# Graph attention: the z sum placed before the next exponential, and one access over two PSUM banks for keys and for values

## The chip, the core and the metric

One core of one Trainium2 chip runs the program. The metric is the device time of one execution in microseconds; smaller is better.

## What is computed

Two graph layers run on 50000 nodes with 96 features and 12500 edges, sorted by destination: three rounds of a gated graph network, then one layer of attention with 8 heads of 12 features. The change lies in the attention, so only that layer is shown; `src` and `dst` are the two ends of each edge.

```python
h = relu(layernorm(x))
Q_h, K_h, V_h = h @ Wq + bq, h @ Wk + bk, h @ Wv + bv     # by heads
E = edge_attr @ We + be
score = K_h[src] * Q_h[dst] / sqrt(12) * E
score = exp(clip(score.sum(-1), -5.0, 5.0))
msg = V_h[src] * score
wV = segment_sum(msg, dst)
Z = segment_sum(score, dst)
x = x + wV / (Z + 1e-06)
```

## The kernel before

The program is a row of phases with a barrier between them. The last phase is the attention. It walks over the edges in 33 units (`EDGE_UNITS`) of three tiles (`J`) of 128 edges, one edge to a partition. Each engine has its own hand-written order of steps, and semaphores join them.

The phase has two parts. The first walks backwards over the edges and makes `q_all`, the query of every edge's destination times the edge's own features. The second, in which the change lies, walks forward; for unit u it does the following.

- ScalarE normalises the gathered source rows (`norm_sources`, L1346, three instructions), TensorE turns them (`turn_sources`, L1274), ScalarE copies the turned tile out of PSUM (`sources_out`, L1371), and TensorE multiplies by the weights of keys and values (`project`, L1297) into one of two buffers `projs`, each two PSUM banks wide. A tile's result has 192 columns, 96 keys and 96 values; tiles 0 and 1 lie side by side in the first bank, tile 2 in the second.
- VectorE (DVE) multiplies keys by queries (`key_by_query`, L1436), sums over each head (`scores`, L1441) and clips (L1444). ScalarE takes the exponential (`weigh`, L1393) into the last eight columns of `msg`, and DVE multiplies the values by it (`messages`, L1452).
- TensorE turns `msg` so that edges run along the free axis (`sum_edges`, L1306), DVE adds up the edges of one destination with a scan (`carry`, L1462), and TensorE turns the sums back into the one bank `back` (`turn_back`, L1313).
- ScalarE reads the eight weight sums of every tile from `back` and adds 1e-6 (`z_of`, L1388); DVE inverts them (`mix_up`: L1468), multiplies (L1470) and adds the node's own row (L1475), into `dst_h`.
- GpSimd (POOL) scatters the finished rows to `out` by indirect DMAs, one for each tile, three for each unit (L1261), after a wait on `mixed` at a unit's first tile. Ahead of that it ends the gathers of source rows (L684) and waits until all have landed.

DVE's order in unit u is `carry(u-1)`, `messages(u)`, `key_by_query(u+1)`, `scores(u+1)`, `mix_up(u-1)`; in the earlier units the statistics of source rows (L1421) follow, and after unit 8 the moments of the second half of them. ScalarE's order is the one that the change touches:

```python
weigh(0)
for u in range(EDGE_UNITS):
    if u + 1 < EDGE_UNITS:
        weigh(u + 1)
    if u:
        z_of(u - 1)
    if u + 3 < EDGE_UNITS:
        sources_out(u + 3)
    if u + NORM_RING < EDGE_UNITS:
        norm_sources(u + NORM_RING)
z_of(EDGE_UNITS - 1)
```

Of the kernel before, what the change touches and what calls it, by code (L numbers as in the profile page):

```python
# [25 lines left out]
C = 96  # L26
ROUNDS = 3
HEADS = 8
HEAD_DIM = C // HEADS
P = 128  # L30
J = 3
# [66 lines left out]
def build(nc, x, src_col, dst_col, dst_next_col, dst_tile, dst_tile_before, src_tab, rank_tab,  # L98
# [24 lines left out]
    with ExitStack() as ctx:  # L123
# [1041 lines left out]
        with phase() as st:  # L1165
# [27 lines left out]
                return bank[:, 0:J * cols].rearrange("p (j c) -> p j c", j=J)  # L1193

            KV = 2 * C
            TILES_OF_BANK = (slice(0, 2), slice(2, J))

            def of_bank(u, b, first):

                tiles = (2, J - 2)[b]  # L1200
                return projs[u % 2][:, b, 0:tiles * KV].rearrange("p (j c) -> p j c", j=tiles)[:, :, first:first + C]

            in_loaded = [sem(f"att_in_loaded{k}", st) for k in range(RING)]
            back_loaded = [sem(f"att_back_loaded{k}", st) for k in range(BACK_RING)]
# [61 lines left out]
            @block.tensor  # L1266
            def _(pe):
                pe.wait_ge(ones_ready, 1)

                def turn_sources(u):  # L1270
                    pe.wait_ge(s_normed, u + 1)
                    wait(pe, s_t_ready, u)
                    for j in range(J):
                        last = nc.tensor.transpose(turn[0:C, P * j:P * (j + 1)], hs[u % NORM_RING][:, j, :], ident[:])  # L1274
                    last.then_inc(s_turned, 1)

                def turn_destinations(n):

                    pe.wait_ge(d_normed, n + 1)
                    wait(pe, scanned_back, n - 1)  # L1280
                    for j in range(J):
                        last = nc.tensor.transpose((turn, sums)[n % 2][0:C, P * j:P * (j + 1)], hd[n % NORM_RING][:, j, :], ident[:])  # L1282
                    last.then_inc(d_turned, 1)

                def project_query(n):
                    pe.wait_ge(scanned_back, n + 1)
                    wait(pe, q_copied, n - 1)
                    for j in range(J):
                        last = nc.tensor.matmul(projs[n % 2][:, 0, C * j:C * (j + 1)], hd_t[n % 2][:, P * j:P * (j + 1)], w_q_sb[:], start=True, stop=True)  # L1289
                    last.then_inc(q_projected, 1)  # L1290

                def project(u, tiles=range(J)):
                    if tiles[0] == 0:
                        pe.wait_ge(s_t_ready, u + 1)
                        wait(pe, msg_ready, u - 1)
                    for j in tiles:
                        last = nc.tensor.matmul(projs[u % 2][:, j // 2, KV * (j % 2):KV * (j % 2 + 1)], hs_t[u % 2][:, P * j:P * (j + 1)], w_kv_sb[:],  # L1297
                                                start=True, stop=True)
                    if j == J - 1:
                        last.then_inc(projected, 1)  # L1300

                def sum_edges(u):
                    pe.wait_ge(msg_ready, u + 1)
                    wait(pe, carried, u)
                    for j in range(J):
                        last = nc.tensor.transpose(sums[0:M_COLS, P * j:P * (j + 1)], msg[u % 2][:, j, :], ident[:])  # L1306
                    last.then_inc(summed, 1)

                def turn_back(u):
                    pe.wait_ge(carried, u + 1)  # L1310
                    wait(pe, mix_done, u)
                    for j in range(J):
                        last = nc.tensor.transpose(back[:, M_COLS * j:M_COLS * (j + 1)], sum_t[u % 2][:, P * j:P * (j + 1)],  # L1313
                                                   ident[0:M_COLS, 0:M_COLS])
                    last.then_inc(back_done, 1)

                for n in range(2):
                    turn_destinations(n)
                for n in range(EDGE_UNITS):
                    project_query(n)  # L1320
                    if n + 2 < EDGE_UNITS:
                        turn_destinations(n + 2)
                pe.wait_ge(q_copied, EDGE_UNITS)
                for u in range(2):
                    turn_sources(u)
                    project(u)
                turn_sources(2)
                for u in range(EDGE_UNITS):
                    if u:
                        turn_back(u - 1)  # L1330
                    sum_edges(u)
                    if u + 2 < EDGE_UNITS:
                        project(u + 2)
                    if u + 3 < EDGE_UNITS:
                        turn_sources(u + 3)
                turn_back(EDGE_UNITS - 1)

            @block.scalar
            def _(act):
# [54 lines left out]

                weigh(0)
                for u in range(EDGE_UNITS):
                    if u + 1 < EDGE_UNITS:
                        weigh(u + 1)
                    if u:
                        z_of(u - 1)  # L1400
                    if u + 3 < EDGE_UNITS:
                        sources_out(u + 3)
                    if u + NORM_RING < EDGE_UNITS:
                        norm_sources(u + NORM_RING)
# [3 lines left out]
            def _(dve):  # L1408
# [22 lines left out]

                def key_by_query(u):
                    dve.wait_ge(projected, u + 1)
                    queries = q_all[:, u * J:(u + 1) * J, :]
                    for b, tiles in enumerate(TILES_OF_BANK):
                        nc.vector.tensor_tensor(kq[u % 2][:, tiles], of_bank(u, b, 0), queries[:, tiles], ALU.mult).then_inc(kq_done, 1)  # L1436

                def scores(u):
                    dve.wait_ge(kq_done, 2 * (u + 1))
                    wait(dve, weights_ready, u - 1)  # L1440
                    nc.vector.reduce_sum(score[u % 2][:], kq[u % 2][:].rearrange("p j (h d) -> p j h d", h=HEADS), axis=AXX  # L1441
                                         ).then_inc(score_summed, 1)
                    dve.wait_ge(score_summed, u + 1)
                    nc.vector.tensor_scalar(score[u % 2][:], score[u % 2][:], 5.0, -5.0, ALU.min, ALU.max).then_inc(clipped, 1)  # L1444

                def messages(u):
                    dve.wait_ge(weights_ready, u + 1)
                    wait(dve, summed, u - 1)
                    for b, tiles in enumerate(TILES_OF_BANK):
                        mine = msg[u % 2][:, tiles]  # L1450
                        weights = mine[:, :, C:M_COLS].unsqueeze(3).to_broadcast([P, (2, J - 2)[b], HEADS, HEAD_DIM])
                        last = nc.vector.tensor_tensor(mine[:, :, 0:C].rearrange("p j (h d) -> p j h d", h=HEADS),  # L1452
                                                       of_bank(u, b, C).rearrange("p j (h d) -> p j h d", h=HEADS), weights, ALU.mult)
                    last.then_inc(msg_ready, 1)

                def carry(u):

# [148 lines left out]
```

## Time and profile before

| | us |
|---|---|
| median of three runs | 1581.63 |
| the three runs | 1580.16 to 1584.31 |
| the profiled execution, its time | 1589.7 |
| its span in the profile | 1588.0 |
| DVE busy in the span | 1338.5 (84%) |
| PE busy in the span | 1380.0 (87%) |
| POOL busy in the span | 736.6 (46%) |

All rows of the profile are from the one profiled execution, with times in microseconds from the start of its span. PE is TensorE's matmul, PEld its weight load, DVE is VectorE, ACT is ScalarE, POOL is GpSimd, SP is SyncE. "L1462" is line 1462 of the kernel. In a timeline the second number is the duration, and the bracket tells how long the engine was idle before the instruction and what ended that; where no bracket stands, it was not. "issue" is idle time in which the engine waited for nothing that the profile shows. "x3" merges three instructions of one kind in a row. The granted clock is TensorE's, as a share of 2.4 GHz; its two levels, 1.2 and 2.4 GHz, read 0.5 and 1. The forward part of the attention lies from about 1418 us to the end.

### The profile page before, as it was taken

How to read it: one execution, taken by the hardware profiler on the slowest of the kernel's cores; microseconds unless marked ns; L12 is line 12 of the kernel's file. 1: busy time of each engine (PE TensorE's matmuls, PEld its weight loads, DVE VectorE, ACT ScalarE, POOL GpSimd, SP SyncE). 2: the span in 40 equal slices, each digit the busy share in tenths (PEclk: the TensorE clock that was granted, in tenths of full speed). 3: DMA queues.
4: the chain of work that ended last, by engine and by line, in shares of the span. 5: the costliest groups of instructions: out<-in, count | busy, mean ns of one | idle time of the engine just before them, and what ended most of it. 6: DMA issues, size and time to landing. Idle time of an engine off the chain costs nothing. (4 is left out here: it accounts for less than half of the span.)

```text
span 1588.0 us, 26452 instructions
## 1 busy us (share of the span) xinstructions
PE 1380.0 (87%) x6450; PEld 1039.7 (65%) x6450; DVE 1338.5 (84%) x3198; ACT 921.5 (58%) x1996; POOL 736.6 (46%) x735
## 2 busy tenths in 40 slices
PE   3988699999899999999999999999989954855763
PEld 1444477776677777777777777777767743844652
DVE  4778699999878799999978798989978868868884
ACT  1222599999888767777733376666643322743441
POOL 6776177775200047740000038777720006777665
PEclk9865799999999999999999999999999985566776
DMA  6997499999722266664543389999994315631220
GB/s 183 312 304 236 122 250 260 257 255 251 192 59 83 78 183 201 202 188 163 182 132 123 117 260 320 327 327 323 327 263 121 105 53 133 179 85 50 69 61 24
DMA packets 158760, 292.34 MB, mean 184 GB/s; under 512 B 26635, under 2 KB 51463, under 8 KB 158669
## 3 DMA queue, kind: packets, MB, share of 16 engines
q1 hardware_dynamic: 111187, 214.16, 40.6%
q0 software_dynamic: 38016, 66.89, 21.2%
q10 hardware_dynamic: 9466, 10.27, 2.2%
q8 instruction: 35, 0.57, 0.2%
q14 instruction: 56, 0.46, 0.1%
HBM read 171.18 MB, written 121.02 MB: 184 GB/s over the span
## 5 line engine op out<-in xcount | busy, mean ns | idle before, releaser
L875 PE MATMUL gates<-w_h,h_t 97*128 97x288 f32 x2952 | 841.7, 410 | 8.3 <-DVE n L1039 7.0
L875 PEld LDWEIGHTS gates<-w_h,h_t 97*128 97x128 f32 x2952 | 523.0, 190 | 126.6 <-DVE n L1039 17.5
L941 ACT ACTIVATE rz<-gates 128x576 f32<-128x576 f32 x492 | 317.6, 645 | 290.3 <-PE gates L879 176.6
L184 POOL DMA_INDIRECT src_h<-h_table,src_row x198 | 215.4, 1088 | 402.4 <-issue 402.1
L1039 DVE TENSOR_TENSOR n<-gates,rz 128x288 f32<-128x288 f32 x492 | 222.6, 453 | 114.2 <-ACT rz L941 89.7
L889 ACT ACTIVATE h_t<-turn 96x384 f32<-96x384 f32 x492 | 234.5, 477 | 9.5 <-PE turn L844 9.3
L896 ACT ACTIVATE n<-n 128x576 f32<-128x576 f32 (+1 forms) x249 | 168.1, 675 | 49.9 <-DVE n L1054 47.0
L879 PE MATMUL gates<-w_f,agg_t 97*128 97x288 f32 x594 | 193.7, 408 | 0.0
L844 PE MATMUL turn<-ident,rows_a 128*96 128x128 f32 x1083 | 178.8, 273 | 14.6 <-issue 13.1
L1074 DVE TENSOR_TENSOR diff<-rz,diff 128x576 f32<-128x576 f32 (+1 forms) x249 | 184.5, 741 | 0.0
L844 PEld LDWEIGHTS turn<-ident,rows_a 128*96 128x96 f32 x1083 | 126.3, 126 | 87.0 <-issue 37.9
L684 POOL DMA_INDIRECT src_h<-out,src_row x99 | 94.7, 957 | 146.8 <-issue 140.8
L1054 DVE TENSOR_TENSOR n<-aside,n 128x576 f32<-128x576 f32 x189 | 141.6, 749 | 0.0
L879 PEld LDWEIGHTS gates<-w_f,agg_t 97*128 97x128 f32 x594 | 113.5, 191 | 31.9
L184 POOL DMA_INDIRECT dst_h<-in_x,dst_safe x99 | 107.3, 1084 | 46.5 <-issue 28.2
L1067 DVE TENSOR_TENSOR diff<-rows_a,n 128x576 f32<-128x576 f32 (+1 forms) x166 | 123.3, 743 | 5.5 <-DMA out<-diff 5.1
L1261 POOL DMA_INDIRECT out<-dst_h,scatter_idx x99 | 97.3, 983 | 43.6 <-issue 35.1
L813 POOL DMA_DIRECT2D h_table<-diff x66 | 63.8, 967 | 111.5 <-DVE diff L1074 79.5
L193 POOL DMA_INDIRECT src_h<-in_x,src_idx x99 | 93.7, 946 | 35.3 <-issue 29.6
L487 DVE BATCH_NORM_STATS2 x_stats<-x_rows 128x6 f32<-128x96 f32 x393 | 71.8, 245 | 29.5 <-DMA x_rows<-in_x 29.1
L1030 DVE TENSOR_TENSOR_SCAN agg_t<-run_marks,agg_t,aside 96x384 f32<-96x384 f32 x96 | 96.3, 1003 | 0.0
L910 ACT ACTIVATE rows_b<-rows_a,x_moment 128x96 f32<-128x96 f32 x197 | 83.0, 456 | 13.0 <-DMA rows_a<-in_x 13.0
(170 smaller groups left out, 1675.3 us busy)
## 6 DMA issues: line engine op xcount, KB each, us to landing
h_table<-n SPq DMA_DIRECT2D x162, 288.0 KB, 3.0
rows_a<-h_table SPq DMA_DIRECT2D x162, 288.0 KB
x_rows<-in_x SPq DMA_DIRECT2D x65, 288.0 KB
rows_a<-in_x SPq DMA_DIRECT2D x65, 288.0 KB
h_table<-diff POOLq DMA_DIRECT2D x65, 288.0 KB, 5.9
rows_b<-in_x SPq DMA_DIRECT2D x65, 288.0 KB
out<-n SPq DMA_DIRECT2D x65, 288.0 KB, 7.1
out<-diff POOLq DMA_DIRECT2D x65, 288.0 KB, 7.3
```

What stands on the lines that cost most here:

```text
L184: nc.gpsimd.indirect_dma_start(dest[:, t], None, table, bass.IndirectOffsetOnAxis(ap=idx[:, t:t + 1], axis=0)).then_inc(done, 16)
L844: last = nc.tensor.transpose(turn[0:C, P * j:P * (j + 1)], state_of(s)[:, s.slot(k), j, :], ident[:])
L875: last = nc.tensor.matmul(gates[par][:, j, 0:G3], h_t[par][:, P * j:P * (j + 1)], w_h[:], start=True, stop=True)
L879: last = nc.tensor.matmul(gates[par][:, j, C:C + G3], agg_t[k % 2][:, P * j:P * (j + 1)], s.weight[:], start=False, stop=True, skip_group_ ...
L889: nc.scalar.activation(h_t[(s.first + k) % 2][0:C, :], turn[0:C, 0:U], ACTF.Relu if s.norm else ACTF.Copy).then_inc(h_t_ready, 1)
L896: nc.scalar.activation(pair_of(n, s, k, w), pair_of(n, s, k, w), ACTF.Tanh).then_inc(n_ready, w)
L941: nc.scalar.activation(rz[:, s.slot(k)], gates[(s.first + k) % 2][:, :, C:G3], ACTF.Sigmoid).then_inc(rz_ready, 1)
L1039: nc.vector.tensor_tensor(n[:, slot], gates[(s.first + k) % 2][:, :, 0:C], rz[:, slot, :, 0:C], ALU.mult).then_inc(mul_done, 1)
L1054: nc.vector.tensor_tensor(pre, aside[:, 0:G3].unsqueeze(1).to_broadcast([P, w, G3]), pre, ALU.add).then_inc(pre_ready, w)
L1067: nc.vector.tensor_tensor(out_, h_, n_, ALU.subtract).then_inc(diff_done, w)
L1074: nc.vector.tensor_tensor(d, rz[:, slot:slot + w, :, C:2 * C], d, ALU.mult).then_inc(zdiff_done, w)
L1261: nc.gpsimd.indirect_dma_start(out, bass.IndirectOffsetOnAxis(ap=scatter_idx[:, t:t + 1], axis=0), dst_h[:, t], None, bounds_check=N_NODES ...
```

## The change

ScalarE's two steps `weigh(u + 1)` and `z_of(u - 1)` change places. The projection writes its three tiles 256 columns apart, so that tiles 0 and 1 start at columns 0 and 256 of the first bank and tile 2 at column 0 of the second; since a bank has 512 columns, all three lie at one step, and DVE reads the keys of three tiles, and later the values, in one access each.

```diff
--- before.py
+++ after.py
@@ -1193,12 +1193,11 @@
                 return bank[:, 0:J * cols].rearrange("p (j c) -> p j c", j=J)
 
             KV = 2 * C
-            TILES_OF_BANK = (slice(0, 2), slice(2, J))
-
-            def of_bank(u, b, first):
-
-                tiles = (2, J - 2)[b]
-                return projs[u % 2][:, b, 0:tiles * KV].rearrange("p (j c) -> p j c", j=tiles)[:, :, first:first + C]
+            KV_STEP = 256
+
+            def keys_or_values(u, first):
+
+                return projs[u % 2][:].rearrange("p b f -> p (b f)")[:, 0:J * KV_STEP].rearrange("p (j f) -> p j f", f=KV_STEP)[:, :, first:first + C]
 
             in_loaded = [sem(f"att_in_loaded{k}", st) for k in range(RING)]
             back_loaded = [sem(f"att_back_loaded{k}", st) for k in range(BACK_RING)]
@@ -1294,7 +1293,7 @@
                         pe.wait_ge(s_t_ready, u + 1)
                         wait(pe, msg_ready, u - 1)
                     for j in tiles:
-                        last = nc.tensor.matmul(projs[u % 2][:, j // 2, KV * (j % 2):KV * (j % 2 + 1)], hs_t[u % 2][:, P * j:P * (j + 1)], w_kv_sb[:],
+                        last = nc.tensor.matmul(projs[u % 2][:, j // 2, KV_STEP * (j % 2):KV_STEP * (j % 2) + KV], hs_t[u % 2][:, P * j:P * (j + 1)], w_kv_sb[:],
                                                 start=True, stop=True)
                     if j == J - 1:
                         last.then_inc(projected, 1)
@@ -1394,10 +1393,10 @@
 
                 weigh(0)
                 for u in range(EDGE_UNITS):
+                    if u:
+                        z_of(u - 1)
                     if u + 1 < EDGE_UNITS:
                         weigh(u + 1)
-                    if u:
-                        z_of(u - 1)
                     if u + 3 < EDGE_UNITS:
                         sources_out(u + 3)
                     if u + NORM_RING < EDGE_UNITS:
@@ -1431,12 +1430,10 @@
 
                 def key_by_query(u):
                     dve.wait_ge(projected, u + 1)
-                    queries = q_all[:, u * J:(u + 1) * J, :]
-                    for b, tiles in enumerate(TILES_OF_BANK):
-                        nc.vector.tensor_tensor(kq[u % 2][:, tiles], of_bank(u, b, 0), queries[:, tiles], ALU.mult).then_inc(kq_done, 1)
+                    nc.vector.tensor_tensor(kq[u % 2][:], keys_or_values(u, 0), q_all[:, u * J:(u + 1) * J, :], ALU.mult).then_inc(kq_done, 1)
 
                 def scores(u):
-                    dve.wait_ge(kq_done, 2 * (u + 1))
+                    dve.wait_ge(kq_done, u + 1)
                     wait(dve, weights_ready, u - 1)
                     nc.vector.reduce_sum(score[u % 2][:], kq[u % 2][:].rearrange("p j (h d) -> p j h d", h=HEADS), axis=AXX
                                          ).then_inc(score_summed, 1)
@@ -1446,12 +1443,10 @@
                 def messages(u):
                     dve.wait_ge(weights_ready, u + 1)
                     wait(dve, summed, u - 1)
-                    for b, tiles in enumerate(TILES_OF_BANK):
-                        mine = msg[u % 2][:, tiles]
-                        weights = mine[:, :, C:M_COLS].unsqueeze(3).to_broadcast([P, (2, J - 2)[b], HEADS, HEAD_DIM])
-                        last = nc.vector.tensor_tensor(mine[:, :, 0:C].rearrange("p j (h d) -> p j h d", h=HEADS),
-                                                       of_bank(u, b, C).rearrange("p j (h d) -> p j h d", h=HEADS), weights, ALU.mult)
-                    last.then_inc(msg_ready, 1)
+                    mine = msg[u % 2]
+                    weights = mine[:, :, C:M_COLS].unsqueeze(3).to_broadcast([P, J, HEADS, HEAD_DIM])
+                    nc.vector.tensor_tensor(mine[:, :, 0:C].rearrange("p j (h d) -> p j h d", h=HEADS),
+                                            keys_or_values(u, C).rearrange("p j (h d) -> p j h d", h=HEADS), weights, ALU.mult).then_inc(msg_ready, 1)
 
                 def carry(u):
 
```

On ScalarE the sum `att_z_inv` moves ahead of the exponential `att_msg`. These are its rows from the first four units' norms on, before; `att_hs` are the normalised sources, `att_hs_t` their turned copy:

```order
L1346 ACTIVATE att_hs<-src_h,att_src_moment 128x96 x12
L1371 COPY att_hs_t<-att_turn 96x384 x3
L1393 ACT_TABLE_LOAD
L1393 ACTIVATE att_msg<-att_score 128x3x8 x2
L1371 COPY att_hs_t<-att_turn 96x384
L1346 ACTIVATE att_hs<-src_h,att_src_moment 128x96 x3
L1393 ACTIVATE att_msg<-att_score 128x3x8
L1388 ACTIVATE att_z_inv<-att_back,att_small 128x24
L1371 COPY att_hs_t<-att_turn 96x384
```

and with the change:

```order
L1345 ACTIVATE att_hs<-src_h,att_src_moment 128x96 x12
L1370 COPY att_hs_t<-att_turn 96x384 x3
L1392 ACT_TABLE_LOAD
L1392 ACTIVATE att_msg<-att_score 128x3x8 x2
L1370 COPY att_hs_t<-att_turn 96x384
L1345 ACTIVATE att_hs<-src_h,att_src_moment 128x96 x3
L1387 ACTIVATE att_z_inv<-att_back,att_small 128x24
L1392 ACTIVATE att_msg<-att_score 128x3x8
L1370 COPY att_hs_t<-att_turn 96x384
```

The z sum (L1388 before, L1387 now) and the exponential (L1393, now L1392) have changed places in this and every later unit; the table load stands once, at the same place, and nothing else has moved.

On DVE one unit near the end of the loop, before, from the products (`att_msg`) to the next carry scan (`att_sum_t`):

```order
L1452 TENSOR_TENSOR att_msg<-att_proj,att_msg 128x2x96
L1452 TENSOR_TENSOR att_msg<-att_proj,att_msg 128x96
L1436 TENSOR_TENSOR att_kq<-att_proj,att_q_all 128x192
L1436 TENSOR_TENSOR att_kq<-att_proj,att_q_all 128x96
L1441 TENSOR_REDUCE att_score<-att_kq 128x24
L1444 TENSOR_SCALAR att_score<-att_score 128x24
L1468 RECIPROCAL att_z_inv<-att_z_inv 128x24
L1470 TENSOR_TENSOR att_mix<-att_back,att_z_inv 128x288
L1475 TENSOR_TENSOR dst_h<-dst_h,att_mix 128x288
L1462 SCALAR_TENSOR_TENSOR att_sum_t<-att_goes_on,att_sum_t,att_sums 104x384
```

and with the change:

```order
L1448 TENSOR_TENSOR att_msg<-att_proj,att_msg 128x3x96
L1433 TENSOR_TENSOR att_kq<-att_proj,att_q_all 128x288
L1438 TENSOR_REDUCE att_score<-att_kq 128x24
L1441 TENSOR_SCALAR att_score<-att_score 128x24
L1463 RECIPROCAL att_z_inv<-att_z_inv 128x24
L1465 TENSOR_TENSOR att_mix<-att_back,att_z_inv 128x288
L1470 TENSOR_TENSOR dst_h<-dst_h,att_mix 128x288
L1457 SCALAR_TENSOR_TENSOR att_sum_t<-att_goes_on,att_sum_t,att_sums 104x384
```

Two products of values by weights have become one over three tiles, and two products of keys by queries one of 288 columns; the order of the rest is the same.

## Rows read from the trace of the kernel before

**Rows 1.** Chain that ended last, by line, window from 1560 us; shares of that window.
```profile
by line: POOL out L1261 32.1%; issue 24.6%; POOLq L1261 0.5%
```

**Rows 2.** Line L1261: duration in ns (min/median/max), first and last start.
```profile
L1261 POOL DMA_INDIRECT out<-dst_h,scatter_idx x99: 977/982/1022, 1439.1 to 1575.6; - x99
```

**Rows 3.** POOL's timeline: start us, us, instruction, [idle before <-releaser].
```profile
1439.07 1.02 POOL L1261 DMA_INDIRECT out<-dst_h,scatter_idx  x1 [3.36 <-DMA src_h<-out,src_row]
...
1468.73 0.98 POOL L1261 DMA_INDIRECT out<-dst_h,scatter_idx  x1 [0.31 <-issue]
1472.46 0.98 POOL L1261 DMA_INDIRECT out<-dst_h,scatter_idx  x1 [2.75 <-DVE dst_h L1475]
...
1575.59 0.98 POOL L1261 DMA_INDIRECT out<-dst_h,scatter_idx  x1 [0.30 <-issue]
```

**Rows 4.** Timeline of one unit of the later half, same columns, three engines and POOL.
```profile
1504.86 1.18 ACT L1346 ACTIVATE att_hs<-src_h,att_src_moment 128x96 f32<-128x96 f32 x3
...
1505.28 1.01 DVE L1462 TENSOR_TENSOR_SCAN att_sum_t<-att_goes_on,att_sum_t,att_sums 104x384 f32<-104x384 f32 x1
...
1506.21 0.49 DVE L1452 TENSOR_TENSOR att_msg<-att_proj,att_msg 128x192 f32<-128x192 f32 x2
...
1506.35 0.49 PE L1313 MATMUL att_back<-ident,att_sum_t 104*128 104x104 f32 x3 [1.96 <-DVE att_sum_t L1462]
1506.62 0.51 DVE L1436 TENSOR_TENSOR att_kq<-att_proj,att_q_all 128x192 f32<-128x192 f32 x2
...
1507.16 0.45 DVE L1441 TENSOR_REDUCE att_score<-att_kq 128x24 f32<-128x288 f32 x1
...
1507.65 0.18 DVE L1444 TENSOR_SCALAR att_score<-att_score 128x24 f32<-128x24 f32 x1
...
1507.99 0.26 ACT L1388 ACTIVATE att_z_inv<-att_back,att_small 128x24 f32<-128x24 f32 x1
...
1508.29 0.30 DVE L1468 RECIPROCAL att_z_inv<-att_z_inv 128x24 f32<-128x24 f32 x1 [0.46 <-ACT att_z_inv L1388]
...
1509.12 0.46 DVE L1475 TENSOR_TENSOR dst_h<-dst_h,att_mix 128x288 f32<-128x288 f32 x1
1509.50 1.01 DVE L1462 TENSOR_TENSOR_SCAN att_sum_t<-att_goes_on,att_sum_t,att_sums 104x384 f32<-104x384 f32 x1
1510.38 0.98 POOL L1261 DMA_INDIRECT out<-dst_h,scatter_idx  x1 [0.66 <-issue]
```

**Rows 5.** Groups of instructions: busy us, mean ns | idle before <-releaser.
```profile
L1468 DVE RECIPROCAL att_z_inv<-att_z_inv 128x24 f32<-128x24 f32 x33 | 10.0, 303 | 16.6 <-ACT att_z_inv L1388 16.6
```

**Rows 6.** DVE's timeline, two reciprocals of the earlier half, one unit apart.
```profile
1434.92 0.30 DVE L1468 RECIPROCAL att_z_inv<-att_z_inv 128x24 f32<-128x24 f32 x1 [0.46 <-ACT att_z_inv L1388]
...
1440.09 0.30 DVE L1468 RECIPROCAL att_z_inv<-att_z_inv 128x24 f32<-128x24 f32 x1 [0.46 <-ACT att_z_inv L1388]
```

**Rows 7.** Timeline of one unit at the low clock, columns as in rows 3.
```profile
1472.51 0.49 DVE L1452 TENSOR_TENSOR att_msg<-att_proj,att_msg 128x192 f32<-128x192 f32 x2
...
1475.78 0.85 PE L1274 MATMUL att_turn<-ident,att_hs 128*96 128x128 f32 x3
...
1476.72 0.47 ACT L1371 COPY att_hs_t<-att_turn 96x384 f32<-96x384 f32 x1 [2.16 <-PE att_turn L1274]
...
1477.10 1.18 ACT L1346 ACTIVATE att_hs<-src_h,att_src_moment 128x96 f32<-128x96 f32 x3
...
1478.17 0.18 DVE L1444 TENSOR_SCALAR att_score<-att_score 128x24 f32<-128x24 f32 x1
```

**Rows 8.** Groups of DVE instructions by shape, from 1418 us on.
```profile
L1470 DVE TENSOR_TENSOR att_mix<-att_back,att_z_inv 128x288 f32<-128x288 f32 x33 | 15.1, 458 | 1.1
...
L1436 DVE TENSOR_TENSOR att_kq<-att_proj,att_q_all 128x192 f32<-128x192 f32 x32 | 11.1, 346 | 0.0
```

**Rows 9.** Windows: PE, PEld, DVE, ACT, POOL busy, granted clock, DMA share, GB/s.
```profile
1469.00:1565.00 96.00, 68.98 (x332) 57.44 (x330) 82.20 (x228) 40.65 (x127) 65.55 (x67) 0.73 0.20 60
1572.00:1588.00 16.00, 0.00 (x0) 0.00 (x0) 0.00 (x0) 0.00 (x0) 3.66 (x4) 0.50 0.03 10
```

## Prediction

> **What bounds the kernel now.** The change touches only the last phase, so I read the end first. The chain that ended last, cut to the window from 1560 us, holds POOL's scatter (L1261) and gaps called "issue", no arithmetic [rows 1]: the end is 99 scatters, one after another on one engine. The view of line L1261 shows what they cost: 977 to 1022 ns each, hardly any spread [rows 2]. POOL's own timeline shows how closely they follow each other [rows 3]. From 1439.07 to 1468.73 twenty-three start-to-start steps take 29.66 us, 1.290 us a step; here POOL is late, the units it writes have long been mixed, and it runs at its own pace. At 1472.46 it stands still 2.75 us until DVE's `dst_h` add (L1475), and from then on it is DVE that sets the pace.
>
> The timeline of one later unit shows how [rows 4]. DVE goes from carry scan (L1462) at 1505.28 to the next at 1509.50, 4.22 us a unit. POOL needs only 3 x 1.290 = 3.87 us of it: the add ends at 1509.58, the scatter starts at 1510.38, 0.80 us later, after an idle time of 0.66 us instead of the usual 0.30. Inside DVE's 4.22 us there is one hole: the clip (L1444) ends at 1507.83, the reciprocal (L1468) starts at 1508.29, idle 0.46 us, released by ScalarE's z sum (L1388). That sum ran at 1507.99, although PE's `att_back`, its input, had ended at 1506.84 and ScalarE's norms at 1506.04. It stood behind the exponential, which needs the clip. The groups of lines say that this happens in every unit: 33 reciprocals, 16.6 us of idle, all by L1388 [rows 5]. Earlier units have the same hole at a longer step, 5.17 us, because source statistics lie in them [rows 6].
>
> **The change part by part.**
>
> *The z sum ahead of the exponential.* No instruction is added; two change places on ScalarE. z then runs once `att_back` and the norms are done, beside DVE's products, and the reciprocal can follow the clip at once: 0.46 us a unit, to 0.54 if it starts 0.08 us before the clip's end, as the scan at 1509.50 does behind the add [rows 4]. I take 0.46. Behind the earlier z now waits the exponential, and behind that the copy and norms of later sources. The exponential loses at most z's 0.26 us and costs nothing: `messages`, which needs it, stands on DVE behind reciprocal, mix, add and carry scan, 2.1 us after the reciprocal's start. The copy waits for PE's turn anyway, 2.16 us even at the low clock [rows 7]. If that cover were gone, 0.26 us a unit would come back. The table is loaded once, as before.
>
> What is late next is the clock's doing. Where PE's clock is low, PE's sums, projection and turn take longer [rows 7]: products done at 1473.00, turn ended 1476.63, norms ended 1478.28, 5.28 us after the products. z of that unit then ends 0.26 us later, 0.04 us passes to DVE, and from a reciprocal to the end of the next but one products is 1.21 + 0.93 + 0.46 = 2.60 us [rows 4]. That loop spans two units: 5.28 + 0.26 + 0.04 + 2.60 = 8.18, so 4.09 us a unit. In this state only 0.13 of the 0.46 us comes back after unit 8; before it, the 5.17 us step hides the loop.
>
> *One access in place of two.* Keys by queries: 128x192 and 128x96 start at 1506.62, and the reduction that waits for both starts 0.54 us on. A product of 288 elements out of PSUM exists already, the mix: 458 ns [rows 8], starting 0.49 us before its dependent. Saved: 0.05. Messages: 0.41 us to the next start now; 0.38 as the 458 ns add is followed [rows 4]. Saved: 0.03. Together 0.08 us a unit. No row shows one access over two banks. If the second bank cost nothing, that is the price; if it doubled the element time, with (458 - 346) / 96 = 1.17 ns an element [rows 8], each access would be 0.34 us longer, 0.67 us a unit, more than all that is saved. I take the first, since the mix is nearest: same element count, three tiles at a step, from PSUM. PE's six projection matmuls a unit write the same number of columns elsewhere: nothing.
>
> *The sum.* DVE's unit becomes 5.17 - 0.54 = 4.63 us up to unit 8, then 3.68 us at the high clock and 4.09 at the low one. Over 1469 to 1565 the granted clock is 0.73 [rows 9], so 0.46 of the time is at 2.4 GHz and 0.54 at 1.2, and the mean step 0.46 x 3.68 + 0.54 x 4.09 = 3.90 us. Before, DVE was 2.75 - 0.30 = 2.45 us late at unit 8. Eight steps at 0.54 us bring it 4.32 us forward: 1.87 us early. In the 22 steps to unit 30 it loses 22 x (3.90 - 3.87) = 0.7 us of this lead. So POOL never waits again, and its scatters are the bound: the 99th starts at 1439.07 + 98 x 1.290 = 1565.5 in place of 1575.59, 10.1 us earlier. The start of the first scatter stays, since it waits for gathers that the change does not touch, and the 11.4 us behind the last scatter stay too. The profiled execution takes 1589.7 us, span 1588.0; it would become 1579.6, span 1577.9. The runs' median is 8.1 us below it; I take the same 10.1 us off it: **1571.5 us**, 0.64% less. About 0.3% (4.7 us) is what a measurement of this kernel can tell from no change.
>
> **The rivals.**
> 1. *The low clock stays on in the second half.* For it: at 0.73 the clock is low half of the time already. Against: for the other half it is high. Then the step is 4.09 us, 22 x 0.22 = 4.8 us are lost against a lead of 1.87, POOL ends 3.0 us later than forecast: gain 7.1, 1574.5 us.
> 2. *The second bank costs double, or z stays late.* With doubled element time a unit gets 0.67 - 0.54 = 0.13 us longer, 33 x 0.13 = 4.3 us; with z as late as now only the 0.08 us of the joined accesses remain, 33 x 0.08 = 2.6 us gained. That the sum doesn't get ahead would be the change not doing what it says; against it is the idle ScalarE from 1506.04 [rows 4]. Time: 1579.0 to 1585.9 us, and within 0.3% of the time before.
> 3. *POOL's scatters are held while DVE's add of two SBUF tiles runs* (L1475, 0.46 us), once DVE is never idle beside them. One hold in a unit makes POOL's unit 3.87 + 0.46 = 4.33 us; 33 of them from 1439.07 end at 1582.0 in place of 1576.57: 5.4 us slower, 1587.0 us. The point from which it decides is 0.35 us of hold in a unit (4.22 - 3.87). Against: every unit has this add already, and the longest of 99 scatters is 1022 ns [rows 2]; and with DVE idle, after 1572 us, a scatter takes 0.98 us [rows 3, 9], as in the dense stretch. The Trainium skill, "SBUF — State Buffer", section "SBUF: two separate sides", has a rule that speaks for this rival: a DVE instruction with two SBUF inputs and a GpSimd instruction that reads SBUF exclude each other for the whole instruction. By that rule alone a scatter would now and then be as much longer as the add; this trace does not show it, 1022 ns at most.
> 4. *POOL paces itself faster without the recorder.* The runs are 8.1 us below the profile, so some of the profiled times may be the recorder's. Then DVE is the bound, 4.3 + 22 x 0.54 = 16.2 us earlier at unit 30 if the clock is high throughout: 1565.4 us.
>
> **How the numbers follow.** Forecast (POOL's pace) 0.63; rival 1 0.15; rival 2 0.12; rival 3 0.04; rival 4 0.06. The range takes in the forecast, rival 1, run-to-run spread (the three runs lie within 4.2 us), and a part of rival 4 below and of a partly late z above: 1567 to 1577. Faster by over 0.3%: forecast, rivals 1 and 4, 0.84, less 0.02 for a gain that falls short: 0.82. Within 0.3%: rival 2 and those: 0.14. Slower: rival 3: 0.04.
>
> **What would show it.** Right: the reciprocal's idle time by z falls from 16.6 us to under 6; products and keys appear 33 times each at about 0.46 us; the 99 scatters run with 0.30 us between nearly all; the last scatter starts near 1565 us; DVE's last add lies several microseconds earlier than that. Rival 1 shows as idle of about 0.3 us at the reciprocal under the low clock and gaps of 0.66 us on POOL after unit 20; rival 2 as accesses near 0.8 us, or 0.46 us of idle still there; rival 3 as scatters of 1.4 us. The prediction is wrong if the last scatter starts after 1571 us, or if it starts near 1565 and the time does not follow.

## The result, and the profile after

Over 20 runs each the changed kernel took 1579.1 us at the median (1575.83 to 1583.28), the kernel before 1584.06 (1580.03 to 1588.38): a ratio of 0.9969, with a 95% interval of 0.9959 to 0.9978. That is 5 us, half of the 10.1 that were forecast, and the time lies outside the range. The profiled execution took 1575.83 us, its span is 1574.1. The ratios further below leave out two executions, of 1851.8 and 2060.5 us, with a granted clock of 0.72 and 0.65.

Three steps came as the prediction describes them. First DVE's unit; the timeline of one, at the high clock, from carry scan to carry scan:

```profile
1492.25 1.01 DVE L1457 TENSOR_TENSOR_SCAN att_sum_t<-att_goes_on,att_sum_t,att_sums 104x384 f32<-104x384 f32 x1
1493.18 0.43 DVE L1448 TENSOR_TENSOR att_msg<-att_proj,att_msg 128x288 f32<-128x288 f32 x1
1493.53 0.45 DVE L1433 TENSOR_TENSOR att_kq<-att_proj,att_q_all 128x288 f32<-128x288 f32 x1
1494.01 0.45 DVE L1438 TENSOR_REDUCE att_score<-att_kq 128x24 f32<-128x288 f32 x1
1494.49 0.18 DVE L1441 TENSOR_SCALAR att_score<-att_score 128x24 f32<-128x24 f32 x1
1494.58 0.29 DVE L1463 RECIPROCAL att_z_inv<-att_z_inv 128x24 f32<-128x24 f32 x1
1494.91 0.46 DVE L1465 TENSOR_TENSOR att_mix<-att_back,att_z_inv 128x288 f32<-128x288 f32 x1
1495.40 0.46 DVE L1470 TENSOR_TENSOR dst_h<-dst_h,att_mix 128x288 f32<-128x288 f32 x1
1495.78 1.01 DVE L1457 TENSOR_TENSOR_SCAN att_sum_t<-att_goes_on,att_sum_t,att_sums 104x384 f32<-104x384 f32 x1
```

The unit takes 1495.78 - 1492.25 = 3.53 us, against 4.22 [rows 4]. The reciprocal follows 0.09 us behind the start of the clip, where it was 0.64. The products start 0.35 us ahead of their follower and the keys 0.48 us, in place of 0.41 and 0.54. The groups of the same lines:

```profile
L1433 DVE TENSOR_TENSOR att_kq<-att_proj,att_q_all 128x288 f32<-128x288 f32 x33 | 14.8, 447 | 7.2 <-PE att_proj L1296 7.2
...
L1448 DVE TENSOR_TENSOR att_msg<-att_proj,att_msg 128x288 f32<-128x288 f32 x33 | 14.3, 432 | 5.0 <-ACT att_msg L1392 5.0
...
L1463 DVE RECIPROCAL att_z_inv<-att_z_inv 128x24 f32<-128x24 f32 x33 | 9.8, 297 | 3.5 <-ACT att_z_inv L1387 3.5
```

One access over two banks costs 447 and 432 ns, no more than the mix out of one bank [rows 8]. The reciprocals wait for z 3.5 us in four places, where it was 16.6 us in all 33 [rows 5].

Second POOL: its scatters run from one end to the other at their own pace. Line L1260 and its idle times, and four scatters of its timeline:

```profile
L1260 POOL DMA_INDIRECT out<-dst_h,scatter_idx x99: 977/982/1267, 1434.6 to 1561.7; - x99
...
  issue: 27.4, 90
  DMA src_h<-out,src_row: 3.4, 1
  DVE dst_h L1470: 2.4, 8
```

```profile
1434.58 1.02 POOL L1260 DMA_INDIRECT out<-dst_h,scatter_idx  x1 [3.39 <-DMA src_h<-out,src_row]
...
1494.16 0.98 POOL L1260 DMA_INDIRECT out<-dst_h,scatter_idx  x1 [0.30 <-issue]
1495.45 1.27 POOL L1260 DMA_INDIRECT out<-dst_h,scatter_idx  x1 [0.30 <-issue]
...
1561.72 0.98 POOL L1260 DMA_INDIRECT out<-dst_h,scatter_idx  x1 [0.31 <-issue]
```

The last one starts 127.1 us after the first, where it was 136.5 [rows 3]. DVE's last reciprocal starts at 1540.3 us, more than 21 us ahead of that. Third, POOL does not wait for DVE any more. The chain that ended last names only POOL and the landing of its own gathers from 1300 to 1425 us, the window in which the attention begins (by line), and only POOL again from 1524 us to its last scatter:

```profile
by line: POOL src_h L684 68.4%; issue 22.5%; DMA src_h<-out,src_row 2.0%; POOLq L1256 0.0%; POOLq L145 0.0%
```

Most of the stretch between is put down to DVE there, and that has to be read with care. The view crosses over to DVE at this scatter, the first of the 24th unit:

```profile
1509.52 0.46 DVE L1470 TENSOR_TENSOR dst_h<-dst_h,att_mix 128x288 f32<-128x288 f32 x1
...
1523.70 0.46 DVE L1470 TENSOR_TENSOR dst_h<-dst_h,att_mix 128x288 f32<-128x288 f32 x1
...
1524.37 0.98 POOL L1260 DMA_INDIRECT out<-dst_h,scatter_idx  x1 [0.30 <-DVE dst_h L1470]
```

The add at 1523.70, which the view names, is that of the 28th unit. The 24th unit's own add started at 1509.52, so the scatter starts 14.4 us after the end of the add that it needs. All eight scatters with this releaser were idle for the usual 0.30 us, and no unit's first scatter comes less than 8.9 us after the end of its own add: none of them waited. So from the attention's start on, the changed kernel is a row of 96 gathers and 99 scatters on POOL, and the profile shows a gain of 9.4 us between first and last scatter. The runs show 5. The experiments ask where the rest is.

### The profile page after: what moved, and what is told of

The parts are those of the page before. It is cut to its first block and busy times, and to the rows that moved or that the text cites. A ratio compares the mean times of both kernels' runs of the same rounds, so it can differ in the third digit from the quotient of the medians.

```text
span 1574.1 us, 26386 instructions
## 1 busy us (share of the span) xinstructions
PE 1350.0 (86%) x6450; PEld 1011.0 (64%) x6450; DVE 1330.0 (84%) x3132; ACT 923.0 (59%) x1996; POOL 738.4 (47%) x735
## 5 line engine op out<-in xcount | busy, mean ns | idle before, releaser
L1039 DVE TENSOR_TENSOR n<-gates,rz 128x288 f32<-128x288 f32 x492 | 228.7, 465 | 107.5 <-ACT rz L941 86.8
L889 ACT ACTIVATE h_t<-turn 96x384 f32<-96x384 f32 x492 | 234.5, 477 | 10.2 <-PE turn L844 10.1
L1067 DVE TENSOR_TENSOR diff<-rows_a,n 128x576 f32<-128x576 f32 (+1 forms) x166 | 123.4, 743 | 9.5 <-DMA out<-diff 9.3
L1260 POOL DMA_INDIRECT out<-dst_h,scatter_idx x99 | 98.3, 993 | 33.2 <-issue 27.4
L813 POOL DMA_DIRECT2D out<-diff x66 | 65.1, 986 | 54.4 <-DMA out<-n 42.3
```

The source lines that it names most:

```text
L889: nc.scalar.activation(h_t[(s.first + k) % 2][0:C, :], turn[0:C, 0:U], ACTF.Relu if s.norm else ACTF.Copy).then_inc(h_t_ready, 1)
L1039: nc.vector.tensor_tensor(n[:, slot], gates[(s.first + k) % 2][:, :, 0:C], rz[:, slot, :, 0:C], ALU.mult).then_inc(mul_done, 1)
L1260: nc.gpsimd.indirect_dma_start(out, bass.IndirectOffsetOnAxis(ap=scatter_idx[:, t:t + 1], axis=0), dst_h[:, t], None, bounds_check=N_NODES ...
```

## The experiments

The quantity that settles it is not in the total: stages ahead of the attention move its start, marked by DVE's first memset of the phase, from 1308.3 to 1314.9 us in these profiles, whichever kernel it is. So all times here count from that memset. The first forward reciprocal (L1468 before, L1463 after) marks where DVE's forward part gets going, that is, how long the backward part took. "Long" is the number of scatters of over 1.05 us; ratios are to the kernel before, with 95% intervals.

| profile | first forward reciprocal | last reciprocal | first scatter | last scatter | long | ratio |
|---|---|---|---|---|---|---|
| before (the one shown) | 110.0 | 255.5 | 124.6 | 261.1 | 0 | |
| before_again | 106.4 | 252.1 | 125.3 | 257.7 | 1 | 0.9994 (0.9982 to 1.0006) |
| before_3 | 105.0 | 251.4 | 125.1 | 257.0 | 0 | |
| before_4 | 105.5 | 251.7 | 125.3 | 257.2 | 1 | |
| before_5 | 104.5 | 251.0 | 125.6 | 256.6 | 1 | |
| warm_before | 103.1 | 249.8 | 125.5 | 255.4 | 1 | 0.9983 (0.9968 to 0.9999) |
| the change | 105.3 | 231.2 | 125.5 | 252.6 | 3 | 0.9969 (0.9959 to 0.9978) |
| after_again | 110.5 | 236.5 | 124.4 | 252.7 | 8 | 0.9981 (0.9969 to 0.9993) |
| z_only | 104.2 | 234.5 | 125.2 | 252.8 | 7 | 0.9967 (0.9954 to 0.9980) |
| joined_only | 104.9 | 246.6 | 125.1 | 256.4 | 23 | 0.9987 (0.9976 to 0.9998) |
| joined_mix_psum | 107.8 | 249.8 | 125.9 | 255.4 | 0 | 0.9983 (0.9967 to 0.9999) |
| warm_after | 102.5 | 228.5 | 126.4 | 255.1 | 9 | 0.9989 (0.9975 to 1.0004) |
| third_scatter | 105.4 | 230.9 | 125.6 | 233.0 | 0 | 0.9840 (0.9810 to 0.9869) |
| tiles98 | 104.7 | 230.3 | 123.4 | 250.0 | 7 | 0.9951 (0.9936 to 0.9966) |
| after_mix_psum | 105.5 | 231.7 | 125.3 | 251.5 | 0 | 0.9959 (0.9945 to 0.9973) |
| tiles98_mix_psum | 104.9 | 231.0 | 123.0 | 247.9 | 0 | 0.9938 (0.9921 to 0.9955) |

**The kernel before, four times more.** No edit.

> The kernel before, unchanged, to see how far its attention phase varies between executions. Theory A (the attention before ends when DVE lets it, so its length depends on when TensorE's clock rises in the backward part; the execution profiled first was a late case): from the phase's first memset to the last scatter's start it took 1261.1 us minus 1000, that is 261.1 us, there; here it is shorter, 254 to 261 us, if the clock rises earlier than at 1389 us, and POOL's waits for DVE shrink with it. Rival B (the attention before always takes 261 us, and what the change gains there is lost elsewhere): 261 us again, within 1 us, with POOL's waits the same. Time: 1584 us, ratio 1.000 within 0.002 by both.

> The kernel before once more, for its attention phase. Theory A: from the first memset to the last scatter's start it takes the first forward reciprocal's time plus 151.3 us (151.1 and 151.3 in the two profiles so far), with that reciprocal anywhere from 104 to 111 us after the memset, later where TensorE's clock rises later in the backward part; the middle of several executions is near 257 us, since the medians of before and of the change lie 4 to 5 us apart and the change's phase takes 252.6. Rival B: 261 us.

> As the run ahead of it: by theory A the first forward reciprocal 104 to 111 us after the memset, the last scatter 151.3 us behind it; by rival B 261 us.

> As the two runs ahead of it: by theory A the first forward reciprocal 104 to 111 us after the memset, the last scatter 151.3 us behind it; by rival B 261 us.

The last scatter came at 257.7, 257.0, 257.2 and 256.6 us, 151.3 to 152.1 us behind the first forward reciprocal. The execution on which the prediction rests, with 261.1, stands apart; the mean of the other four is 257.1. Rival B's 261 us did not come again. What differs is when TensorE's clock rises in the backward part. The first profile of before, four projections of queries late in that part (start us, duration, and idle before it where there was some):

```profile
1384.94 1.43 PE L1289 MATMUL att_proj<-w_q_sb,att_hd_t 97*128 97x96 f32 x6
...
1386.81 1.43 PE L1289 MATMUL att_proj<-w_q_sb,att_hd_t 97*128 97x96 f32 x6
...
1389.98 0.91 PE L1289 MATMUL att_proj<-w_q_sb,att_hd_t 97*128 97x96 f32 x6
...
1391.74 0.91 PE L1289 MATMUL att_proj<-w_q_sb,att_hd_t 97*128 97x96 f32 x6 [0.52 <-DVE att_hd_t L1499]
```

The same in the changed kernel's profile, in which this code is untouched:

```profile
1353.39 1.43 PE L1288 MATMUL att_proj<-w_q_sb,att_hd_t 97*128 97x96 f32 x6
...
1355.26 1.43 PE L1288 MATMUL att_proj<-w_q_sb,att_hd_t 97*128 97x96 f32 x6
...
1360.19 0.91 PE L1288 MATMUL att_proj<-w_q_sb,att_hd_t 97*128 97x96 f32 x6 [0.52 <-DVE att_hd_t L1494]
...
1366.24 0.91 PE L1288 MATMUL att_proj<-w_q_sb,att_hd_t 97*128 97x96 f32 x6 [0.51 <-DVE att_hd_t L1494]
```

At the low clock (granted 0.50 from 1315 to 1388 us in the first profile, from 1310 to 1357 us in the second) six matmuls take 1.43 us and a step 1.87, without idle time between; at the high one (0.97 from 1389 to 1400 us, 0.92 from 1358 to 1395 us) 0.91 us, and four steps (1360.19 to 1366.24) 1.51 us each, with TensorE waiting for DVE. In the profile that the prediction used, the clock rose only near 1389 us, 74 us after the memset; in the other it rose near 1358, 49 us after it. The 13 or so low steps that the first has more cost 0.36 us each, some 4.7 us, and the first forward reciprocal stands at 110.0 and 105.3. The profiles of before among themselves say the same: 17 steps of 1.87 us in the first one, 7, 4, 5 and 1 in the other four, and the first reciprocal comes the earlier the fewer they are.

**The changed kernel once more.** No edit.

> The changed kernel, unchanged. Theory A: its attention is POOL's row of 96 gathers and 99 scatters from start to end, so from the first memset to the last scatter's start it takes 252.6 us again, within 1 us, whatever the clock does; ratio 0.997. Rival B: it varies by several us, as other stages do, and is longer here than 252.6; ratio 0.994 or less in some executions.

Here the backward part was long too, the first reciprocal stood at 110.5, later than in any profile of before, and the last scatter still came at 252.7. A backward part as late as this cost the kernel before some 4 us and the changed kernel nothing. That the two profiles agree to 0.1 us is in part chance: the first scatter came 1.1 us earlier, and from first to last it took 1.2 us longer, with 8 long scatters in place of 3. And little more lateness would have shown. POOL and DVE come nearest at the tenth unit:

```profile
1467.09 0.46 DVE L1470 TENSOR_TENSOR dst_h<-dst_h,att_mix 128x288 f32<-128x288 f32 x1
...
1469.99 0.98 POOL L1260 DMA_INDIRECT out<-dst_h,scatter_idx  x1 [0.30 <-issue]
```

The scatter starts 2.45 us after its add's end, where 0.80 us would be a wait [rows 4]: DVE was 1.65 us ahead. The prediction had forecast 1.87 for an execution with such a backward part. The ratio, 0.9981, is nearer to 1 than 0.997, and its interval overlaps the first one.

**The two halves of the change.** `z_only` is the kernel before with this alone:

```diff
+                    if u:
+                        z_of(u - 1)
                     if u + 1 < EDGE_UNITS:
                         weigh(u + 1)
-                    if u:
-                        z_of(u - 1)
```

`joined_only` is the change without it.

> Only the exchange of z and exponential on ScalarE, the accesses left in two. Theory A: DVE gains 0.46 to 0.54 us a unit, enough to run ahead of POOL, so POOL's pace gives the whole gain: ratio 0.997, 252.6 us within 1 us in the attention, scatters 0.30 us apart. If the two parts add up instead (rival C), it gives some three quarters of the change's gain, ratio 0.998, and POOL waits for DVE in the second half.

> Only the joined accesses (keys and values 256 columns apart), the exponential left ahead of z. In the profile of the change the products start 0.35 and the reduction 0.48 us behind their forerunners in place of 0.41 and 0.54, so 0.12 us a unit, 4 us over 33 units, where DVE sets the pace. Theory A: DVE stays the bound but comes 4 us nearer to POOL's pace: ratio 0.9975 to 0.9985 and gaps of 0.66 us on POOL in the later half. Rival C (the parts add up): 0.999, a quarter of the change's gain. The reciprocal's idle time stays near 16.6 us by both.

`z_only` gives all of the gain: 252.8 us and 0.9967, so the two parts do not add up. The joined accesses shorten DVE's run from first to last reciprocal from 145.5 to 146.5 us in the profiles of before to 141.7, by the 4 us expected, and yet the last scatter came at 256.4. The expected gaps of 0.66 us on POOL did not come either. DVE's last reciprocal was 9.8 us ahead of the last scatter, where it is 5.6 in all profiles of before, so POOL was not waiting for DVE at the end. Its timeline shows what did; two adds into `dst_h`, the scatters beside them, and the scan:

```profile
1471.44 0.46 DVE L1470 TENSOR_TENSOR dst_h<-dst_h,att_mix 128x288 f32<-128x288 f32 x1
...
1471.55 1.20 POOL L1260 DMA_INDIRECT out<-dst_h,scatter_idx  x1 [0.30 <-issue]
1471.82 1.01 DVE L1457 TENSOR_TENSOR_SCAN att_sum_t<-att_goes_on,att_sum_t,att_sums 104x384 f32<-104x384 f32 x1
...
1475.52 0.46 DVE L1470 TENSOR_TENSOR dst_h<-dst_h,att_mix 128x288 f32<-128x288 f32 x1
...
1475.63 1.20 POOL L1260 DMA_INDIRECT out<-dst_h,scatter_idx  x1 [0.30 <-issue]
```

POOL does not wait for a semaphore there, the gaps are 0.30 us. But 23 scatters, one to a unit from the seventh to the 29th, are long. Most start 0.11 us after the add has started and take 1.20 us in place of 0.98 (all of them 1.08 to 1.25). Three scatters to a unit then take 3 x 1.287 + 0.22 = 4.08 us, which is DVE's own step (1475.52 - 1471.44 = 4.08): POOL, which would catch up with DVE, is held by each add in turn and goes at DVE's pace, a fixed distance behind it: from the ninth to the 30th unit the first scatter starts 5.24 to 5.29 us after its own add's end.

**Is it the add?** The add reads `dst_h` and `mix`, both in SBUF. `joined_mix_psum` is `joined_only` with the product in a free PSUM bank instead:

```diff
...
-                    nc.vector.tensor_tensor(mix[u % 2][:].rearrange("p j (h d) -> p j h d", h=HEADS),
+                    nc.vector.tensor_tensor(by_tile(mix_bank).rearrange("p j (h d) -> p j h d", h=HEADS),
...
-                    nc.vector.tensor_tensor(mine, mine, mix[u % 2][:], ALU.add).then_inc(mixed, 1)
+                    nc.vector.tensor_tensor(mine, mine, by_tile(mix_bank), ALU.add).then_inc(mixed, 1)
```

> The joined accesses alone, and besides the product `mix` written to the free eighth PSUM bank, so that the add into `dst_h` (L1470) has one input in SBUF and not two. With the joined accesses alone 22 scatters, one a unit, took 1.19 to 1.25 us in place of 0.98, each started 0.05 to 0.11 us after such an add and ended 0.2 to 0.3 us late. Theory H (the add holds the scatter because both read SBUF): here no scatter is over 1.05 us, POOL runs at 1.29 us a scatter until it meets DVE, and the last scatter starts 252.5 to 254.5 us after the phase's first memset in place of 256.5; ratio to before 0.997 to 0.998. Rival K (it is the scan or something else that runs then): as many long scatters, 256.5 us, ratio 0.9987.

```profile
L1261 POOL DMA_INDIRECT out<-dst_h,scatter_idx x99: 980/985/1022, 1438.1 to 1567.6; - x99
```

No scatter is longer than 1022 ns (the row is the line of the scatters: min, median, max in ns). The end, 255.4 us, missed the expected 252.5 to 254.5: the clock rose late here, with the first reciprocal at 107.8, and DVE set the end again, 5.6 us behind its last reciprocal. Counted from the first reciprocal the last scatter came after 147.6 us, against 151.5 in `joined_only`: the hold's 4 us are gone.

A rival is that scatters merely fell at other moments in this kernel. The traces speak against it: two scatters start 0.07 us after an add here and take 0.98 us. The clearest pair comes from two runs further below, `tiles98` and `tiles98_mix_psum`, which have the shorter row of 98 tiles and differ in the add's second input, first in SBUF and then in PSUM:

```profile
1536.06 0.46 DVE L1470 TENSOR_TENSOR dst_h<-dst_h,att_mix 128x288 f32<-128x288 f32 x1
...
1536.24 1.13 POOL L1260 DMA_INDIRECT out<-dst_h,scatter_idx  x1 [0.30 <-issue]
```

```profile
1541.98 0.46 DVE L1471 TENSOR_TENSOR dst_h<-dst_h,att_mix_bank 128x288 f32<-128x288 f32 x1
...
1542.16 0.98 POOL L1261 DMA_INDIRECT out<-dst_h,scatter_idx  x1 [0.30 <-issue]
```

At the same 0.18 us after the add's start the scatter takes 1.13 us in the one and 0.98 in the other. So it is the add with two SBUF inputs, and not the scan, which runs in both.

The same was done to the changed kernel, whose steps of POOL and DVE meet only now and then, and once more together with a shorter row (further below).

> The changed kernel with `mix` in the free PSUM bank, so that the add into `dst_h` has one input in SBUF. Theory H (such adds hold scatters): no scatter over 1.05 us, where the changed kernel had 3 and 7 of 1.25 us in its two profiles; first to last scatter 126.2 us (98 steps of 1.288) in place of 127.1 and 128.3; the time 1 to 2 us below the change, ratio to before 0.996 to 0.997. If the holds are not what makes POOL's row longer than 126.2 us: 127 to 128.5 us again.

```profile
L1261 POOL DMA_INDIRECT out<-dst_h,scatter_idx x99: 977/982/1022, 1437.3 to 1563.5; - x99
```

First to last scatter took 126.2 us, as expected, against 127.1 and 128.3 with 3 and 8 long scatters; the ratio is 0.9959, its interval overlapping that of the change.

**TensorE's clock raised early.** `warm_before` and `warm_after` are the kernel before and the change with multiplications into an unused bank:

```diff
...
+                def keep_busy(times):
+                    for _ in range(times):
+                        nc.tensor.matmul(idle_out[:, 0:P], ident[:], ident[:], start=True, stop=True)
+
+                keep_busy(24)
                 for n in range(2):
                     turn_destinations(n)
                 for n in range(EDGE_UNITS):
                     project_query(n)
+                    if n < 7:
+                        keep_busy(2)
+                    if n == 6:
+                        keep_busy(10)
```

> The kernel before, with multiplications of the identity into an unused PSUM bank while TensorE waits in the backward part (24 at its start, 2 in each of the first 7 units, 10 more after the seventh; their results are not used), so that the clock is high there early. Theory A: the queries end some 76 to 79 us after the phase's first memset (81.7 and 85.3 in the two profiles of before), the first forward reciprocal comes at 101 to 104 us (106.4 and 110.0), the last scatter at 253 to 256 us (257.7 and 261.1), and the time falls by 2 to 5 us: ratio 0.997 to 0.999. Rival B (the clock there is not what makes the attention before longer or shorter): 258 to 261 us and a ratio of 1.000.

> The changed kernel with the same multiplications into an unused bank as in the run on the kernel before, so that the clock is high early in the backward part. Theory A: DVE comes earlier still, POOL's pace stays the bound: last scatter 252.6 us after the first memset, within 0.7 us, and the ratio to before that of the change, 0.997 (0.998 was the same aid's effect on the kernel before, 2 us). Rival B: the clock helps the changed kernel as much, 2 to 4 us more: 0.995.

The kernel before did as theory A has it: the granted clock was 0.96 from 1345 to 1390 us, the first of them 34 us after the memset, the last multiplication of the queries started at 78.2 us, the first reciprocal came at 103.1 and the last scatter at 255.4. The changed kernel did not: DVE was done earlier than ever, at 228.5, but the last scatter came 2.5 us late. The clock gave it nothing, as expected, but the ratio of 0.9989 missed the expected 0.997: 1.0 us lies in the gathers (first scatter at 126.4), and the nine long scatters take 1.4 us more than the change's three. Eight of the nine start 0.06 to 0.09 us after an add; the ninth, of 1.07 us, does not, and what held it and what slowed the gathers was not settled.

**POOL's pace.** `third_scatter` is the change with

```diff
-                for t in range(E_TILES):
+                for t in range(0, E_TILES, J):
```

and the wait for all scatters adapted; it leaves two tiles of three unwritten. `tiles98` is the change with gathers and scatters for the 98 tiles that hold edges and not for the 99th, which is padding alone, their waits adapted.

> The changed kernel with one scatter in three (the first tile of each unit; the rows of the other two tiles are not written to the output). Theory A: POOL's pace is what ends the changed kernel, DVE is long done (its last reciprocal at 231 to 237 us after the first memset, the last scatter at 252.6); so the last scatter moves to 233 to 240 us and the time falls by 12 to 19 us against the change: ratio to before 0.985 to 0.990. Rival B: the end is DVE's or the DMAs' and moves by 4 us at most; ratio 0.995.

```profile
L1260 POOL DMA_INDIRECT out<-dst_h,scatter_idx x33: 980/983/1022, 1438.9 to 1546.3; - x33
...
  DVE dst_h L1470: 67.7, 24
```

The last scatter came at 233.0 us, 2.1 us behind DVE's last reciprocal, and POOL waited for DVE 67.7 us. With scatters out of the way DVE ends the kernel 20 us earlier, so in the changed kernel it is POOL's row that ends it. The total fell by slightly more than expected, 0.984: the tail behind the last scatter was 7.9 us and not 12.4.

> The changed kernel without the 99th tile in the gathers of source rows and in the scatters; that tile holds padding alone. Theory A: POOL's row is shorter by one gather (1.25 us) and one scatter (1.29 us), and its pace is the bound, so the last scatter starts at 250.1 us in place of 252.6 and the time is 2.5 us below the change: ratio to before 0.995 to 0.9965. Rival B (POOL's pace is not the bound): no change against the changed kernel, 0.997.

> The changed kernel without the 99th tile, which is padding alone, and with `mix` in the free PSUM bank. The two savings lie on POOL's row one after the other and should add: first to last scatter 97 x 1.288 = 124.9 us, the last scatter 248.5 to 249.5 us after the first memset (250.0 with 98 tiles alone), ratio to before 0.9935 to 0.9955. If the holds don't matter, as with 98 tiles alone: 250.0 us and 0.995.

One tile less gave 250.0 us, as expected; with the add's input moved too, 247.9, a little under the expected 248.5. `tiles98_mix_psum` leaves out nothing but padding and took 1574.38 us where the kernel before took 1585.52 beside it. Its interval, 0.9921 to 0.9955, lies below the change's, 0.9959 to 0.9978.

## Why the prediction was wrong

- **What bounds the kernel, and the change part by part: right.** The z sum runs ahead, the hole in DVE's unit closes, POOL's own pace ends the kernel. The closed hole gave 0.55 us a unit (0.46 taken), the joined accesses 0.12 (0.08 taken), the second bank cost nothing. In the earlier units both together gave 0.68 (4.49 us in place of 5.17). `z_only` shows that the joined accesses were not needed for the gain.
- **The step that failed is the last one of the sum: "The runs' median is 8.1 us below it; I take the same 10.1 us off it."** The 10.1 us are a difference between two ends: DVE's, 261.1 us after the phase's start in that execution, and POOL's row, forecast at 1565.5 - 1314.5 = 251.0. Only the first moves with the execution. Most of it is DVE's chain behind the backward part, whose length hangs on when the clock rises, and in that execution it rose late. Elsewhere the end lies near 257.1, so 4.0 of the 10.1 us were never there to be gained at the median. The forecast of 1571.5 us is low by 2.4 us more, because it starts from the median of three runs, 1581.63, where 20 gave 1584.06. The time forecast for that execution itself, 1579.6 us, lies 0.5 us from the measured median, but that is luck: the attention began late in that execution, at 1314.5 us where the 16 profiles have 1312.0 in the mean, and POOL's row was taken 1.6 us too short.
- **POOL's row was 1.6 us longer than taken**: 252.6, because the first scatter came 0.9 us later, though the prediction has its start stay, and because 3 long scatters cost some 0.8 us. With 257.1 - 252.6 = 4.5 us the profiles now agree with the runs' 5.0 to half a microsecond.
- **Rival 3 was priced from rows that could not show it.** A hold exists, of up to 0.28 us and not 0.46. The Trainium skill, "SBUF — State Buffer", section "SBUF: two separate sides", has a DVE instruction with two SBUF inputs and a GpSimd instruction that reads SBUF exclude each other for the whole instruction. These runs agree, in part: a transfer that starts early in the add is long (1.20 us against 0.98), and none is when the second input lies in PSUM (1022 ns at most); but the hold ends 0.33 us into the add, not with it, and here the measurement decides. In the profile of before no scatter starts between 0.05 and 0.31 us after an add: in the later half POOL waited for the add and started behind it. So "1022 ns at most" held there without being a rule. In the changed kernel the two steps, 3.53 and 3.87 us, drift past each other, and the hold stays rare: the rival did not decide.
- **Rivals 1, 2 and 4** did not come. Rival 1: the clock was high for most of the later half (granted 0.89 from 1455 to 1552 us in the profile), so the slow loop of 4.09 us was hardly tried. Rival 2: the accesses took 447 and 432 ns and the wait for z fell to 3.5 us. Rival 4: the profiled execution of the changed kernel took 1575.83 us, 3.3 less than its median, so a recorded execution is not longer as such.

## What to carry to other kernels

A gain that is the gap between an old bound and a new one is only as steady as the old bound: before taking it off a median, profile the old kernel several times and see how far that end moves. Where the profiled execution lies well off the median, find out which stage the difference is in, because a new bound may swallow it. Where a view names a releaser, look whether it is the one that the instruction needs. And when an engine runs ahead freely, its meetings with a neighbour's accesses can lock two engines to one step, as with the joined accesses alone.

## What was not expected of the hardware

The hold has a sharp form. Eleven profiles have scatters that start early in an add of two SBUF tiles. One that starts 0.05 us after the add takes 1.25 to 1.27 us, at 0.11 us 1.20 or 1.21, at 0.20 1.11 or 1.12, at 0.30 1.01 or 1.02: it ends some 1.31 us after the add's start whenever it began. One that starts 0.04 us after the add or sooner, or 0.35 to 0.46 us after it, takes 0.98 us as ever. Where POOL's three transfers are slightly quicker than DVE's unit, this repeats in every unit: 23 times in one kernel, 4 us.

There is a hold the other way too. DVE's clip, which reads and writes SBUF, takes 0.18 us. Where it starts 0.52 to 0.75 us after a scatter's start it takes 0.24 to 0.47 us and ends within 0.01 us of that scatter's end, in all 65 such cases of 13 profiles:

```profile
1474.62 0.98 POOL L1261 DMA_INDIRECT out<-dst_h,scatter_idx  x1 [0.30 <-issue]
...
1475.16 0.44 DVE L1444 TENSOR_SCALAR att_score<-att_score 128x24 f32<-128x24 f32 x1
```

This is `before_3`, where the clip ends at 1475.60 with the scatter, and DVE's unit becomes 4.48 us in place of 4.21. So DVE's pace in the kernel before is not free of POOL's: the clips lose 0.1 us in all in the profile that the prediction used and 1.1 in `before_3`. No run tested this hold by an edit.

TensorE's clock rose at quite different times in the same code, 74 and 49 us after the phase's start, with the same instructions ahead of it; why was not found.
